# A recurrent layer: the low part of the state per column, and another order of VectorE's work in a step

## The chip, the cores and the metric

The kernel runs on one core of a Trainium2 chip. The metric is the device time of one launch in microseconds, as the median of several runs.

## The reference

The program is a graph network with two layers. In the first, after a graph attention and a linear attention, an LSTM runs over the 1,250 nodes as one sequence with a state of 512; this is the part the change touches.

```python
def step(carry, x_t):
    h_prev, c_prev = carry
    combined = jnp.concatenate((x_t, h_prev), axis=1)
    f_t = jax.nn.sigmoid(combined @ W_f + b_f)
    i_t = jax.nn.sigmoid(combined @ W_i + b_i)
    c_tilde = jnp.tanh(combined @ W_c + b_c)
    c_t = f_t * c_prev + i_t * c_tilde
    o_t = jax.nn.sigmoid(combined @ W_o + b_o)
    h_t = o_t * jnp.tanh(c_t)
    return ((h_t, c_t), h_t)
_, hs = jax.lax.scan(step, (h0, c0), jnp.swapaxes(x, 0, 1))
```

## The kernel before

The state of 512 lies as four columns of 128 partitions; columns 0 and 1 are the first half (q = 0), columns 2 and 3 the second (q = 1). State and weights are split into a high and a low 16-bit part (`hp`, `w16`), so that TensorE's 16-bit products carry nearly 32-bit accuracy: `hp[..., 30]` is the high part, `hp[..., 31]` the low part. In each step TensorE computes the gates of the first half from all four columns, then those of the second; it starts on columns 0 and 1 as soon as they are there (`s_h[0]`), and takes columns 2 and 3 later (`s_h[1]`). VectorE transposes a half's products out of PSUM (L1860), adds the parts up (L1866), and does the gate arithmetic: terms (L1872), output gate (L1877), cell sum (L1883), high part (L1890), full product (L1891), low part (L1896). ScalarE does the tanh of the gates for both halves (L1736), then the tanh of the cell for both halves (L1741), and then copies the finished state into the sequence (L1746). Each engine works through its program in order; semaphores link them. The feed-forward work of the rows already done is threaded into the same steps for part of the sequence.

Of the kernel before, what the change touches and what calls it, by code (L numbers as in the profile page):

```python
# [11 lines left out]
ALU = mybir.AluOpType  # L12
# [5 lines left out]
N = 1250  # L18
# [1381 lines left out]
def on_act(i):  # L1400
    return (i < WO or i - LNF in (2, 3, 11, 12) or i - LNL in (2, 3)
            or (FF1 <= i < FF2 or i >= XIN) and i % 2 == 1)
# [21 lines left out]
def rows_and_lstm(g, d, x, h, acc, wo_w2, w1, columns, late, spare_rows, spare_column, scale, h_scale):  # L1424
# [7 lines left out]
    with ExitStack() as s0:  # L1432
        def sb(name, shape, dt=F32):
            return s0.enter_context(nc.sbuf_tensor(name, shape, dt))

        def sem(name):
            return s0.enter_context(g.semaphore(f"l_{name}"))
# [4 lines left out]
        hp = sb("l_hp", [P, 2, KC, 2 * SPREAD], F16)  # L1442
        z = sb("l_z", [P, 2, 8])
        th = sb("l_th", [P, KC, GATES + 1])
        terms = sb("l_terms", [P, KC, 2])
        go = sb("l_go", [P, KC])
        tc = sb("l_tc", [P, KC])
        full = sb("l_full", [P, 2, KC])
# [26 lines left out]
        def pair(name):  # L1475
            return [sem(f"{name}{q}") for q in range(2)]

        s_gates, s_turned, s_sum, s_tanh, s_terms, s_open, s_cell, s_tcell, s_full, s_h = [
            pair(n) for n in ("gates", "turned", "sum", "tanh", "terms", "open", "cell", "tcell", "full", "h")]
        s_kept, s_input, s_clean = sem("kept"), sem("input"), sem("clean")  # L1480
        row_pe, row_act, row_dve = sem("row_pe"), sem("row_act"), sem("row_dve")
        s_divided, s_high, s_packed, s_scaled, wx_in, w2_in = (sem("divided"), sem("high"), sem("packed"),
                                                        sem("scaled"), sem("wx_in"), sem("w2_in"))
# [12 lines left out]
        def packing(k, gate_n):  # L1496

            v = wh[:, k, :, :].rearrange("p a n -> p (a n)").rearrange(
                "p (a q r) -> p a q r", q=GATES, r=32)[:, :, gate_n, :]
            o = w16[:, :, k, :, :].rearrange("p a j (b q r) -> p a (j b) q r", q=GATES, r=32)[:, :, :, gate_n, :]  # L1500
            return v, o, scale[:, 0:1] if gate_n < 3 else scale[:, 1:2]
# [23 lines left out]
        def _(pe):  # L1525
# [81 lines left out]
            def rows(par, q, k, first=False, signal=None):  # L1607
                for half in range(2):
                    for v in range(2):
                        for j in range(4):  # L1610
                            mm = pe.matmul(banks[par][q][32 * j:32 * j + 32, 0:128],  # L1611
                                           hp[:, par, k, 30 - 30 * v:62 - 30 * v],
                                           w16[:, half, k, j, 256 * q + 128 * v:256 * q + 128 * v + 128],
                                           start=first and half == 0 and v == 0,
                                           stop=k == KC - 1 and half == 1 and v == 1)
                if signal is not None:
                    mm.then_inc(signal, 1)

            def unread(k):
                for j in range(4):  # L1620
                    pe.matmul(spare[32 * j:32 * j + 2, 0:512], w16[:, 0, k, j, 0:2], w16[:, 0, k, j, :],  # L1621
                              start=True, stop=True)

            def step(t, par, busy=False):
                pe.wait_ge(s_h[0], t + 1)
                rows(par, 0, 0, first=True)
                rows(par, 0, 1)
                rows(par, 1, 0, first=True)
                pe.wait_ge(s_h[1], t + 1)
                rows(par, 0, 2)  # L1630
                rows(par, 0, 3, signal=s_gates[0])
                rows(par, 1, 1)
                rows(par, 1, 2)
                rows(par, 1, 3, signal=s_gates[1])
                unread(0)
                if not busy:
                    unread(1)
                    unread(2)
# [46 lines left out]
        def _(act):  # L1685
# [37 lines left out]
            def lay_input(row, par):  # L1723
                act.activation(turn[:, par, :, :, 0:34:33].rearrange("p q g v -> p q v g"),  # L1724
                               row.rearrange("p (g q v) a -> p (a q) v g", g=GATES, q=2),
                               ACT.Copy).then_inc(s_input, 1)
# [6 lines left out]
            def step(t, par, row, c=0, i=None):  # L1733
                for q in range(2):
                    act.wait_ge(s_sum[q], t + 1)
                    act.activation(th[:, 2 * q:2 * q + 2, 1:],  # L1736
                                   z[:, q, :].rearrange("p (j m) -> p j m", m=GATES), ACT.Tanh,
                                   scale=2.0 ** -Z_BITS).then_inc(s_tanh[q], 1)
                for q in range(2):
                    act.wait_ge(s_cell[q], t + 1)  # L1740
                    act.activation(tc[:, 2 * q:2 * q + 2], th[:, 2 * q:2 * q + 2, 0], ACT.Tanh,  # L1741
                                   scale=0.5).then_inc(s_tcell[q], 1)
                lay_input(row, 1 - par)
                act.wait_ge(s_full[1], t + 1)
                column = slice(t, t + 1) if isinstance(t, int) else bass.ds(t, 1)
                act.activation(h[:, :, column].rearrange("p j a -> p (j a)"), full[:, par, :],  # L1746
                               ACT.Copy).then_inc(s_kept, 1)
                if i is not None and on_act(i):
                    rows_step(c, i)

            act.preload_act_table(ACT.Tanh)
            for i in range(STEPS):
                if on_act(i):
                    rows_step(0, i)
                if WO <= i < WO + M16:
                    v, o, s = packing(*divmod(i - WO, GATES))
# [24 lines left out]
        def _(dve):  # L1781
# [81 lines left out]
            def add_up(t, par, q):  # L1863
                dve.wait_ge(s_turned[q], t + 1)
                three = turn[:, par, q, :, :].rearrange("p g (v e) -> p v g e", e=SPREAD)[:, :, :, 0:3]
                dve.tensor_reduce(z[:, q, :].rearrange("p (v g) -> p v g", g=GATES), three, AX.X,  # L1866
                                  ALU.add).then_inc(s_sum[q], 1)
# [7 lines left out]
            def open_gate(t, q):  # L1875
                two = slice(2 * q, 2 * q + 2)
                dve.scalar_tensor_tensor(go[:, two], th[:, two, 3], 1.0, half_h[:, :], ALU.add,  # L1877
                                         ALU.mult).then_inc(s_open[q], 1)

            def cell_sum(t, q):  # L1880
                two = slice(2 * q, 2 * q + 2)
                dve.wait_ge(s_terms[q], t + 1)
                dve.scalar_tensor_tensor(th[:, two, 0], terms[:, two, 0], 0.5, terms[:, two, 1], ALU.mult,  # L1883
                                         ALU.add).then_inc(s_cell[q], 1)

            def high(t, par, q):
                two = slice(2 * q, 2 * q + 2)
                dve.wait_ge(s_tcell[q], t + 1)
                dve.wait_ge(s_open[q], t + 1)
                dve.tensor_tensor(hp[:, 1 - par, two, 30], go[:, two], tc[:, two], ALU.mult)  # L1890
                dve.tensor_tensor(full[:, par, two], go[:, two], tc[:, two], ALU.mult).then_inc(s_full[q], 1)  # L1891

            def low(t, par, q):
                two = slice(2 * q, 2 * q + 2)
                dve.wait_ge(s_full[q], t + 1)
                dve.tensor_tensor(hp[:, 1 - par, two, 31], full[:, par, two], hp[:, 1 - par, two, 30],  # L1896
                                  ALU.subtract).then_inc(s_h[q], 1)

            def step(t, par, c=0, i=None):
                to_columns(t, par, 0)  # L1900
                add_up(t, par, 0)
                to_columns(t, par, 1)
                cell_terms(t, 0)
                open_gate(t, 0)
                add_up(t, par, 1)
                cell_sum(t, 0)
                cell_terms(t, 1)
                high(t, par, 0)
                cell_sum(t, 1)
                low(t, par, 0)  # L1910
                open_gate(t, 1)
                high(t, par, 1)
                low(t, par, 1)
                if i is not None and on_dve(i):
                    rows_step(c, i)

# [9 lines left out]
            for i in range(STEPS):  # L1926
                if on_dve(i):
                    rows_step(0, i)
                if WO <= i < WO + M16:
                    v, o, s = packing(*divmod(i - WO, GATES))  # L1930
# [9 lines left out]
            g.link(dve, dve.memset(th[:, :, :], 0.0))  # L1940
            dve.memset(turn[:, :, :, :, :], 0.0).then_inc(s_clean, 1)
            g.link(dve, dve.memset(hp[:, 1, :, :], 0.0))
            dve.memset(hp[:, 0, 0:2, :], 0.0).then_inc(s_h[0], 1)
            dve.memset(hp[:, 0, 2:4, :], 0.0).then_inc(s_h[1], 1)
            for c in range(1, CHUNKS):
                a = (c - 1) * W
                for t in range(a - 2 if a else 0, a):
# [8 lines left out]
            with dve.Fori(a + W, N, 2) as t:  # L1956
                step(t, 0)
                step(t + 1, 1)
            dve.wait_ge(s_h[1], N + 1)
            dve.wait_ge(s_kept, N)  # L1960
            dve.scalar_tensor_tensor(x[:, :, 0:N], h[:, :, 0:N], h_scale[:, 1:2], x[:, :, 0:N], ALU.mult, ALU.add)

# [520 lines left out]
```

## Time and profile before

| quantity | value |
|---|---|
| median of 3 runs | 6895.16 us (6894.08 to 6904.81) |
| the profiled execution's own time | 6902.15 us |
| its span | 6900.4 us |
| TensorE busy | 5358.4 us (78%) |
| VectorE busy | 3852.3 us (56%) |
| ScalarE busy | 1917.1 us (28%) |
| recurrent products (L1611), x160000 | 2499.2 us, idle before them 826.7 us for L1896 most |
| transposes (L1860), x2500 | 792.0 us, 317 ns each, idle before them 1212.9 us for L1611 most |
| granted clock, 4500 to 5500 us | 1.00 |

The busy shares are means over the whole program; in the steps of the recurrence no engine is busy throughout. The column of idle time shows that: TensorE waits for VectorE's low part, and VectorE for TensorE's products. 160,000 products are 128 for each of 1,250 steps, and each of VectorE's operations occurs twice in a step, once for each half. The times of single instructions overlap on VectorE: one may start before its predecessor has ended, if it does not need its result.

### The profile page before, as it was taken

What the parts mean: (1) busy time and instruction counts of PE and PEld (TensorE: products, weight loads), DVE (VectorE), ACT (ScalarE), POOL (GpSimd) and SP (SyncE); (2) the same over time, 40 slices, a digit from 0 to 9 for tenths busy, and PEclk for the clock granted to TensorE, in tenths of its full rate; (3) what the DMA queues carried; (4) which work ended last, traced back from release to release, by engine and by line L of the source; (5) the groups of instructions that cost most, each with busy time, mean ns of one, the idle gap of its engine ahead of it and who ended that gap; (6) DMA issues with size and microseconds to landing.
All of it is one profiled execution on the core that took longest, in us unless ns stands there. A gap on an engine that the chain in (4) does not pass through costs nothing. (4 is left out here: it accounts for less than half of the span.)

```text
span 6900.4 us, 407849 instructions
## 1 busy us (share of the span) xinstructions
PE 5358.4 (78%) x179409; PEld 3656.3 (53%) x179409; DVE 3852.3 (56%) x22435; ACT 1917.1 (28%) x8979; POOL 676.9 (10%) x716
## 2 busy tenths in 40 slices
PE   1567957788877788777887778877777777977798
PEld 1223424466655566556665556665555555543445
DVE  6304766656666666666666666666666666562111
ACT  1102008723333333333333333333333332101011
POOL 0622425300000000000000000000000000540000
PEclk7789979899999999999999999999999999997799
DMA  2113546401000000000000000100000000220100
GB/s 75 66 57 87 134 108 181 143 11 29 20 0 0 8 27 25 0 0 6 28 26 0 0 0 26 30 3 0 0 0 0 0 0 36 81 61 25 49 0 16
DMA packets 165412, 234.35 MB, mean 34 GB/s; under 512 B 89741, under 2 KB 128269, under 8 KB 161050
## 3 DMA queue, kind: packets, MB, share of 16 engines
q0 software_dynamic: 41952, 116.33, 6.2%
q1 hardware_dynamic: 123066, 112.80, 5.3%
q8 instruction: 243, 3.98, 0.2%
q14 instruction: 151, 1.24, 0.1%
HBM read 216.51 MB, written 12.55 MB: 33 GB/s over the span
## 5 line engine op out<-in xcount | busy, mean ns | idle before, releaser
L1611 PE MATMUL l_bank<-l_w,l_hp 128*32 128x128 f16 x160000 | 2499.2, 220 | 826.7 <-DVE l_hp L1896 782.6
L1611 PEld LDWEIGHTS l_bank<-l_w,l_hp 128*32 128x32 f16 x160000 | 2259.7, 97 | 1441.3 <-DVE l_hp L1896 1371.2
L1860 DVE STREAM_TRANSPOSE agg<-l_bank 128x128 f32<-128x128 f32 x2500 | 792.0, 317 | 1212.9 <-PE l_bank L1611 1044.2
L1736 ACT ACTIVATE l_th<-l_z 128x8 f32<-128x8 f32 x2500 | 523.8, 210 | 2187.9 <-DVE l_z L1866 2187.9
L1621 PE MATMUL l_spare<-l_w 128*2 128x512 f16 x12312 | 889.5, 379 | 17.6 <-issue 17.6
L2081 POOL DMA_INDIRECT ga_rows<-r_table,dst_t x176 | 167.2, 950 | 4672.4 <-DMA r_table<-c_r 4544.1
L1741 ACT ACTIVATE l_tc<-l_th 128x2 f32<-128x2 f32 x2500 | 490.4, 196 | 464.7 <-DVE l_th L1883 464.7
L1872 DVE SCALAR_TENSOR_TENSOR l_terms<-l_th 128x4 f32<-128x4 f32 x2500 | 356.4, 143 | 256.7 <-ACT l_th L1736 256.7
L1890 DVE TENSOR_TENSOR l_hp<-l_go,l_tc 128x2 f16<-128x2 f32 x2500 | 422.0, 169 | 132.2 <-ACT l_tc L1741 1.4
L1866 DVE TENSOR_REDUCE l_z<-agg 128x8 f32<-128x24 f32 x2500 | 447.0, 179 | 42.5
L1896 DVE TENSOR_TENSOR l_hp<-l_full,l_hp 128x2 f16<-128x2 f32 x2500 | 422.3, 169 | 44.1 <-DVE l_full L1891 0.6
L1891 DVE TENSOR_TENSOR l_full<-l_go,l_tc 128x2 f32<-128x2 f32 x2500 | 384.2, 154 | 1.3 <-issue 1.3
L1883 DVE SCALAR_TENSOR_TENSOR l_th<-l_terms 128x2 f32<-128x2 f32 x2500 | 383.3, 153 | 1.1 <-issue 1.1
L1877 DVE SCALAR_TENSOR_TENSOR l_go<-l_th,l_half_h 128x2 f32<-128x2 f32 x2500 | 379.3, 152 | 0.1
L1746 ACT ACTIVATE xn<-l_full 128x4 f32 (+1 forms) x1250 | 261.8, 209 | 314.0 <-DVE l_full L1891 314.0
L1621 PEld LDWEIGHTS l_spare<-l_w 128*2 128x2 f16 x12312 | 261.1, 84 | 130.6 <-issue 22.4
L1289 PE MATMUL at_bank<-at_rows,at_onehot 128*128 128x512 f32 x352 | 207.5, 673 | 103.3 <-DVE at_rows L1262 55.8
L1724 ACT ACTIVATE agg<-l_xp 128x16 f32 (+1 forms) x1251 | 278.7, 223 | 0.2 <-issue 0.2
L2367 PE MATMUL e_y<-e_hid,e_w 128*128 128x512 f32 (+1 forms) x576 | 221.1, 539 | 0.0
L2396 DVE TENSOR_TENSOR e_masked<-e_h,e_m_all 128x512 f32<-128x512 f32 (+1 forms) x72 | 39.9, 596 | 322.3 <-PE e_h L2352 322.3
L1554 PE MATMUL l_row_bank<-l_xp,w 128*128 128x256 f32 x704 | 198.1, 408 | 19.6 <-ACT l_xp L1703 10.3
L931 PE MATMUL sm_q_bank<-q_sb,sm_spread 128*128 x352 | 182.4, 626 | 26.3 <-DVE sm_k_rows L1035 19.6
(432 smaller groups left out, 5144.0 us busy)
## 6 DMA issues: line engine op xcount, KB each, us to landing
w<-in_g_W SPq DMA_DIRECT2D x128, 128.0 KB, 2.1
w<-in_l_Wx SPq DMA_DIRECT2D x128, 128.0 KB, 2.1
keys<-in_src_by_tile SPq DMA_DIRECT2D x7, 1344.0 KB, 6.6
e_w<-in_e_W SPq DMA_DIRECT2D x2, 4096.0 KB
wh<-in_l_Wh SPq DMA_DIRECT2D x1, 4096.0 KB, 17.5
late<-in_l_Wh SPq DMA_DIRECT2D x1, 4096.0 KB
late<-in_l_Wx SPq DMA_DIRECT2D x1, 4096.0 KB, 12.9
w<-in_g_Wo SPq DMA_DIRECT2D x32, 128.0 KB, 2.3
```

The costliest lines, as they stand in the source:

```text
L1611: mm = pe.matmul(banks[par][q][32 * j:32 * j + 32, 0:128], hp[:, par, k, 30 - 30 * v:62 - 30 * v], w16[:, half, k, j, 256 * q + 128 * v:25 ...
L1621: pe.matmul(spare[32 * j:32 * j + 2, 0:512], w16[:, 0, k, j, 0:2], w16[:, 0, k, j, :], start=True, stop=True)
L1736: act.activation(th[:, 2 * q:2 * q + 2, 1:], z[:, q, :].rearrange("p (j m) -> p j m", m=GATES), ACT.Tanh, scale=2.0 ** -Z_BITS).then_inc(s ...
L1741: act.activation(tc[:, 2 * q:2 * q + 2], th[:, 2 * q:2 * q + 2, 0], ACT.Tanh, scale=0.5).then_inc(s_tcell[q], 1)
L1860: dve.transpose(turn[:, par, q, :, 1:33], banks[par][q][:, 0:128].rearrange("p (m r) -> p m r", r=32)).then_inc(s_turned[q], 1)
L1866: dve.tensor_reduce(z[:, q, :].rearrange("p (v g) -> p v g", g=GATES), three, AX.X, ALU.add).then_inc(s_sum[q], 1)
L1872: dve.scalar_tensor_tensor(terms[:, two, :], th[:, two, 1:3], 1.0, th[:, two, 0:GATES + 1:GATES], ALU.add, ALU.mult).then_inc(s_terms[q], 1)
L1877: dve.scalar_tensor_tensor(go[:, two], th[:, two, 3], 1.0, half_h[:, :], ALU.add, ALU.mult).then_inc(s_open[q], 1)
L1883: dve.scalar_tensor_tensor(th[:, two, 0], terms[:, two, 0], 0.5, terms[:, two, 1], ALU.mult, ALU.add).then_inc(s_cell[q], 1)
L1890: dve.tensor_tensor(hp[:, 1 - par, two, 30], go[:, two], tc[:, two], ALU.mult)
L1891: dve.tensor_tensor(full[:, par, two], go[:, two], tc[:, two], ALU.mult).then_inc(s_full[q], 1)
L1896: dve.tensor_tensor(hp[:, 1 - par, two, 31], full[:, par, two], hp[:, 1 - par, two, 30], ALU.subtract).then_inc(s_h[q], 1)
```

## The change

The low part is now computed straight from the two factors, as one product and subtraction for each column, instead of from the stored full product for two columns. The full product is formed once in a step for all four columns, at the end, for ScalarE's copy alone. `s_h[q]` counts each column, and TensorE waits for column 0 alone ahead of its first group. On VectorE the first half's cell sum now stands ahead of the second half's `add_up`, and the first half's high part ahead of the second's terms. ScalarE's order is as it was.

```diff
             def step(t, par, busy=False):
-                pe.wait_ge(s_h[0], t + 1)
+                pe.wait_ge(s_h[0], t * 2 + 1)
                 rows(par, 0, 0, first=True)
+                pe.wait_ge(s_h[0], t * 2 + 2)
                 rows(par, 0, 1)
                 rows(par, 1, 0, first=True)
-                pe.wait_ge(s_h[1], t + 1)
+                pe.wait_ge(s_h[1], t * 2 + 2)
                 rows(par, 0, 2)
...
-                act.wait_ge(s_full[1], t + 1)
+                act.wait_ge(s_full, t + 1)
...
-                dve.tensor_tensor(hp[:, 1 - par, two, 30], go[:, two], tc[:, two], ALU.mult)
-                dve.tensor_tensor(full[:, par, two], go[:, two], tc[:, two], ALU.mult).then_inc(s_full[q], 1)
-
-            def low(t, par, q):
-                two = slice(2 * q, 2 * q + 2)
-                dve.wait_ge(s_full[q], t + 1)
-                dve.tensor_tensor(hp[:, 1 - par, two, 31], full[:, par, two], hp[:, 1 - par, two, 30],
-                                  ALU.subtract).then_inc(s_h[q], 1)
+                dve.tensor_tensor(hp[:, 1 - par, two, 30], go[:, two], tc[:, two], ALU.mult).then_inc(s_half[q], 1)
+
+            def low(t, par, q, v):
+                one = slice(2 * q + v, 2 * q + v + 1)
+                dve.wait_ge(s_half[q], t + 1)
+                dve.scalar_tensor_tensor(hp[:, 1 - par, one, 31], tc[:, one], go[:, one], hp[:, 1 - par, one, 30],
+                                         ALU.mult, ALU.subtract).then_inc(s_h[q], 1)
+
+            def keep(t, par):
+                dve.tensor_tensor(full[:, par, :], go[:, :], tc[:, :], ALU.mult).then_inc(s_full, 1)
 
             def step(t, par, c=0, i=None):
                 to_columns(t, par, 0)
@@
                 to_columns(t, par, 1)
                 cell_terms(t, 0)
                 open_gate(t, 0)
+                cell_sum(t, 0)
                 add_up(t, par, 1)
-                cell_sum(t, 0)
+                high(t, par, 0)
                 cell_terms(t, 1)
-                high(t, par, 0)
+                low(t, par, 0, 0)
                 cell_sum(t, 1)
-                low(t, par, 0)
+                low(t, par, 0, 1)
                 open_gate(t, 1)
                 high(t, par, 1)
-                low(t, par, 1)
+                low(t, par, 1, 0)
+                low(t, par, 1, 1)
+                keep(t, par)
```

## Rows read from the trace of the kernel before

**Rows 1.** Timeline, one step, to the second cell sum: start us, duration us, engine, line.

```profile
3504.65 0.12 DVE L1872 SCALAR_TENSOR_TENSOR l_terms<-l_th 128x4 f32<-128x4 f32 x1
...
3504.76 0.18 DVE L1866 TENSOR_REDUCE l_z<-agg 128x8 f32<-128x24 f32 x1
...
3505.08 0.19 ACT L1741 ACTIVATE l_tc<-l_th 128x2 f32<-128x2 f32 x1
...
3505.30 0.17 DVE L1890 TENSOR_TENSOR l_hp<-l_go,l_tc 128x2 f16<-128x2 f32 x1
...
3505.45 0.16 DVE L1883 SCALAR_TENSOR_TENSOR l_th<-l_terms 128x2 f32<-128x2 f32 x1
```

**Rows 2.** Timeline, the same step: the two low parts and TensorE's products.

```profile
3505.57 0.17 DVE L1896 TENSOR_TENSOR l_hp<-l_full,l_hp 128x2 f16<-128x2 f32 x1
...
3505.80 1.97 PE L1611 MATMUL l_bank<-l_w,l_hp 128*32 128x128 f16 x128 [0.17 <-DVE l_hp L1896]
...
3506.18 0.17 DVE L1896 TENSOR_TENSOR l_hp<-l_full,l_hp 128x2 f16<-128x2 f32 x1
```

More of the change, by code:

```diff
@@ L1476, in pair @@
             return [sem(f"{name}{q}") for q in range(2)]
-        s_gates, s_turned, s_sum, s_tanh, s_terms, s_open, s_cell, s_tcell, s_full, s_h = [
-            pair(n) for n in ("gates", "turned", "sum", "tanh", "terms", "open", "cell", "tcell", "full", "h")]
-        s_kept, s_input, s_clean = sem("kept"), sem("input"), sem("clean")
+        s_gates, s_turned, s_sum, s_tanh, s_terms, s_open, s_cell, s_tcell, s_half, s_h = [
+            pair(n) for n in ("gates", "turned", "sum", "tanh", "terms", "open", "cell", "tcell", "half", "h")]
+        s_full, s_kept, s_input, s_clean = sem("full"), sem("kept"), sem("input"), sem("clean")
         row_pe, row_act, row_dve = sem("row_pe"), sem("row_act"), sem("row_dve")
@@ L1942, in _ @@
             g.link(dve, dve.memset(hp[:, 1, :, :], 0.0))
-            dve.memset(hp[:, 0, 0:2, :], 0.0).then_inc(s_h[0], 1)
-            dve.memset(hp[:, 0, 2:4, :], 0.0).then_inc(s_h[1], 1)
+            for q in range(2):
+                for j in (2 * q, 2 * q + 1):
+                    dve.memset(hp[:, 0, j, :], 0.0).then_inc(s_h[q], 1)
             for c in range(1, CHUNKS):
@@ L1958, in _ @@
                 step(t + 1, 1)
-            dve.wait_ge(s_h[1], N + 1)
+            dve.wait_ge(s_h[1], 2 * N + 2)
             dve.wait_ge(s_kept, N)
```

## The prediction

> Where the change acts, the kernel is bound by one loop of waits that is run 1,250 times: TensorE's 128 products, VectorE's and ScalarE's short gate arithmetic, and the next state back to TensorE. One step takes about 3.41 us, with TensorE at the full clock. TensorE began 0.06 us after the first low part ended (3505.74) and runs 1.97 us, so the second half's products close the loop [rows 2].
>
> What moves. The cell sum now stands ahead of the second half's gate sum. It needs the terms, done at 3504.77, so it starts at about 3504.80, and the gate sum slips from 3504.76 to about 3504.87 [rows 1]. ScalarE's program still puts the second half's gate tanh ahead of the first half's cell tanh, so the cell tanh moves by the same 0.11 and ends about 3505.38. The first high part starts at 3505.41 instead of 3505.30 [rows 1]. Without the full product between, and with one column, the low part starts some 0.21 behind it instead of 0.27 [rows 1, 2]: 3505.62 for 3505.57. TensorE starts about 0.05 later.
>
> The second half is worse. Its terms are now behind the high part, its cell sum behind the terms and one low part: about 3505.69 for 3505.45 [rows 1]. Cell tanh, high part and low parts follow 0.24 later, since two one-column low parts cost as much as the full product and one low part. The second state is done at 3506.59 for 3506.35 [rows 2]. TensorE has 48 products (0.74 us) to do ahead of it, until 3506.54: of slack there was 0.14, so about 0.10 is lost.
>
> Sum: 0.04 us a step if my issue gaps are all pessimistic, 0.10 as reckoned; likeliest 0.09, or 1,250 x 0.09 = 112 us. The full product moved to the end costs nothing, as VectorE idles there.
>
> The strongest way to the other side: the cell sum slips in without moving the gate sum, the low part per column is short enough, and TensorE starts 0.04 us earlier with no second stall: 6,845 us.
>
> I predict 7,005 us, range 6,945 to 7,065; faster 0.07, within 0.2% 0.06, slower 0.87.

## The result

The kernel after takes 7308.32 us in the median, the kernel before 6902.99 us beside it: a ratio of 1.0588 with a 95% interval of 1.0576 to 1.0599. The change costs about 405 us. The granted clock was 1.00, the level of 2.4 GHz, in the stretch of 5000 to 5500 us in both kernels, so the clock is not what differs.

Three groups of the page of the kernel before, then four of the kernel after (busy us, mean ns of one, then the idle time before them and what ended most of it):

```profile
L1611 PE MATMUL l_bank<-l_w,l_hp 128*32 128x128 f16 x160000 | 2499.2, 220 | 826.7 <-DVE l_hp L1896 782.6
...
L1890 DVE TENSOR_TENSOR l_hp<-l_go,l_tc 128x2 f16<-128x2 f32 x2500 | 422.0, 169 | 132.2 <-ACT l_tc L1741 1.4
...
L1896 DVE TENSOR_TENSOR l_hp<-l_full,l_hp 128x2 f16<-128x2 f32 x2500 | 422.3, 169 | 44.1 <-DVE l_full L1891 0.6
```

```profile
L1611 PE MATMUL l_bank<-l_w,l_hp 128*32 128x128 f16 x160000 | 2703.5, 220 | 1025.5 <-DVE l_hp L1896 918.1
...
L1861 DVE STREAM_TRANSPOSE agg<-l_bank 128x128 f32<-128x128 f32 x2500 | 791.9, 317 | 996.6 <-PE l_bank L1611 823.5
...
L1896 DVE SCALAR_TENSOR_TENSOR l_hp<-l_tc,l_go,l_hp 128x1 f16<-128x1 f32 x5000 | 967.9, 219 | 44.4 <-DVE l_hp L1891 0.5
...
L1891 DVE TENSOR_TENSOR l_hp<-l_go,l_tc 128x2 f16<-128x2 f32 x2500 | 420.6, 168 | 593.2 <-ACT l_tc L1742 463.1
```

TensorE's products had 826.7 us of idle time before them in the kernel before and have 1025.5 now, and their busy time rose from 2499.2 to 2703.5 though no product was added: where the products pause, the record of the group runs on over the pause (below, 128 products are one row of 2.23 us, for 1.97 before). The new low part (L1896) takes 219 ns and occurs four times in a step; the old one took 169 ns and occurred twice. The high part (L1890 before, L1891 after) had 132.2 us of idle time before it, 1.4 of them put down to ScalarE's cell tanh, and now has 593.2, with 463.1 put down to it.

The first and the last gate sum bound the recurrence, and put the whole loss there. They (L1866, now L1867) start at 1438.2 and 5799.5 us before, at 1436.2 and 6199.9 us after: 4361.3 us against 4763.7, a difference of 402.4 where the spans differ by 400.0.

The timeline of one step of the kernel after, in a stretch without row work (start us, duration us, engine, line, and in brackets the idle time before it):

```profile
5201.92 0.32 DVE L1861 STREAM_TRANSPOSE agg<-l_bank 128x128 f32<-128x128 f32 x1 [0.67 <-PE l_bank L1611]
...
5202.59 0.32 DVE L1861 STREAM_TRANSPOSE agg<-l_bank 128x128 f32<-128x128 f32 x1
5202.83 0.12 DVE L1873 SCALAR_TENSOR_TENSOR l_terms<-l_th 128x4 f32<-128x4 f32 x1
...
5202.99 0.16 DVE L1884 SCALAR_TENSOR_TENSOR l_th<-l_terms 128x2 f32<-128x2 f32 x1
5203.07 0.17 DVE L1867 TENSOR_REDUCE l_z<-agg 128x8 f32<-128x24 f32 x1
5203.27 0.21 ACT L1737 ACTIVATE l_th<-l_z 128x8 f32<-128x8 f32 x1 [0.58 <-DVE l_z L1867]
5203.39 0.19 ACT L1742 ACTIVATE l_tc<-l_th 128x2 f32<-128x2 f32 x1
5203.61 0.17 DVE L1891 TENSOR_TENSOR l_hp<-l_go,l_tc 128x2 f16<-128x2 f32 x1 [0.37 <-ACT l_tc L1742]
5203.69 0.16 DVE L1873 SCALAR_TENSOR_TENSOR l_terms<-l_th 128x4 f32<-128x4 f32 x1
5203.81 0.22 DVE L1896 SCALAR_TENSOR_TENSOR l_hp<-l_tc,l_go,l_hp 128x1 f16<-128x1 f32 x1
5203.95 0.16 DVE L1884 SCALAR_TENSOR_TENSOR l_th<-l_terms 128x2 f32<-128x2 f32 x1
5204.02 0.22 DVE L1896 SCALAR_TENSOR_TENSOR l_hp<-l_tc,l_go,l_hp 128x1 f16<-128x1 f32 x1
5204.09 0.68 PEld L1611 LDWEIGHTS l_bank<-l_w,l_hp 128*32 128x32 f16 x48 [1.41 <-DVE l_hp L1896]
5204.09 2.23 PE L1611 MATMUL l_bank<-l_w,l_hp 128*32 128x128 f16 x128 [0.90 <-DVE l_hp L1896]
...
5204.41 0.17 DVE L1891 TENSOR_TENSOR l_hp<-l_go,l_tc 128x2 f16<-128x2 f32 x1
5204.61 0.35 DVE L1896 SCALAR_TENSOR_TENSOR l_hp<-l_tc,l_go,l_hp 128x1 f16<-128x1 f32 x2
...
5205.01 1.13 PEld L1611 LDWEIGHTS l_bank<-l_w,l_hp 128*32 128x32 f16 x80 [0.25 <-DVE l_hp L1896]
...
5205.70 0.32 DVE L1861 STREAM_TRANSPOSE agg<-l_bank 128x128 f32<-128x128 f32 x1 [0.67 <-PE l_bank L1611]
```

The same in the kernel before: the products of one step up to the first transpose, and then from the second transpose to the last low part of the next step. The view ends at 5204.5 us and shows only the first 76 of that step's products. The columns are the same:

```profile
5200.04 1.97 PE L1611 MATMUL l_bank<-l_w,l_hp 128*32 128x128 f16 x128 [0.79 <-DVE l_hp L1896]
...
5200.42 0.17 DVE L1896 TENSOR_TENSOR l_hp<-l_full,l_hp 128x2 f16<-128x2 f32 x1
...
5201.39 0.32 DVE L1860 STREAM_TRANSPOSE agg<-l_bank 128x128 f32<-128x128 f32 x1 [0.81 <-PE l_bank L1611]
...
5202.06 0.32 DVE L1860 STREAM_TRANSPOSE agg<-l_bank 128x128 f32<-128x128 f32 x1
...
5202.42 0.18 DVE L1866 TENSOR_REDUCE l_z<-agg 128x8 f32<-128x24 f32 x1
...
5203.11 0.15 DVE L1883 SCALAR_TENSOR_TENSOR l_th<-l_terms 128x2 f32<-128x2 f32 x1
...
5203.30 0.20 ACT L1741 ACTIVATE l_tc<-l_th 128x2 f32<-128x2 f32 x1 [0.37 <-DVE l_th L1883]
5203.31 0.15 DVE L1877 SCALAR_TENSOR_TENSOR l_go<-l_th,l_half_h 128x2 f32<-128x2 f32 x1
...
5203.46 1.24 PE L1611 MATMUL l_bank<-l_w,l_hp 128*32 128x128 f16 x76 [0.80 <-DVE l_hp L1896]
5203.57 0.17 DVE L1890 TENSOR_TENSOR l_hp<-l_go,l_tc 128x2 f16<-128x2 f32 x1
...
5203.84 0.17 DVE L1896 TENSOR_TENSOR l_hp<-l_full,l_hp 128x2 f16<-128x2 f32 x1
```

A step took 3.41 us before, from TensorE's start to its next start (5200.04 to 5203.46, and 3.41 over many steps); after, the first transposes are 3.78 us apart (5201.92 to 5205.70). The two transposes of a step are 0.67 us apart in both kernels. Two things make the 0.37, and each is read as one difference:

- **The later start.** TensorE starts 1.50 us behind the second transpose (5204.09 less 5202.59), for 1.39 before (5203.46 less 5202.06 gives 1.40, the median over 200 steps 1.39): 0.11 us more.
- **The stall.** After 48 weight loads TensorE's weight side is idle for 0.25 us and then does the other 80, released by the last low part. From TensorE's start to the first transpose it takes 1.61 us (5205.70 less 5204.09) for 1.35 (5201.39 less 5200.04): 0.26 us more.

### The profile page after: what moved, and what is told of

It reads as the page before. It is cut to its first block and busy times, and to the rows that moved or that the text cites. A ratio compares the mean times of both kernels' runs of the same rounds, so it can differ in the third digit from the quotient of the medians.

```text
span 7300.4 us, 410223 instructions
## 1 busy us (share of the span) xinstructions
PE 5560.6 (76%) x179409; PEld 3659.9 (50%) x179409; DVE 4270.2 (58%) x23687; ACT 1919.1 (26%) x8979; POOL 680.0 (9%) x716
## 5 line engine op out<-in xcount | busy, mean ns | idle before, releaser
L1611 PE MATMUL l_bank<-l_w,l_hp 128*32 128x128 f16 x160000 | 2703.5, 220 | 1025.5 <-DVE l_hp L1896 918.1
L1896 DVE SCALAR_TENSOR_TENSOR l_hp<-l_tc,l_go,l_hp 128x1 f16<-128x1 f32 x5000 | 967.9, 219 | 44.4 <-DVE l_hp L1891 0.5
L1891 DVE TENSOR_TENSOR l_hp<-l_go,l_tc 128x2 f16<-128x2 f32 x2500 | 420.6, 168 | 593.2 <-ACT l_tc L1742 463.1
L1867 DVE TENSOR_REDUCE l_z<-agg 128x8 f32<-128x24 f32 x2500 | 437.2, 175 | 42.6
L1884 DVE SCALAR_TENSOR_TENSOR l_th<-l_terms 128x2 f32<-128x2 f32 x2500 | 397.4, 159 | 0.0
L1878 DVE SCALAR_TENSOR_TENSOR l_go<-l_th,l_half_h 128x2 f32<-128x2 f32 x2500 | 378.8, 152 | 0.0
L852 POOL DMA_INDIRECT sm_k_rows<-k_table,dst_t x176 | 166.7, 947 | 369.5 <-DVE dst_t L993 188.4
```

The source lines that it names most:

```text
L1611: mm = pe.matmul(banks[par][q][32 * j:32 * j + 32, 0:128], hp[:, par, k, 30 - 30 * v:62 - 30 * v], w16[:, half, k, j, 256 * q + 128 * v:25 ...
L1896: dve.scalar_tensor_tensor(hp[:, 1 - par, one, 31], tc[:, one], go[:, one], hp[:, 1 - par, one, 30], ALU.mult, ALU.subtract).then_inc(s_h[ ...
```

## The experiments

Each was timed in three rounds beside the kernel before. "Step" is the period in the stretch of 5000 to 5500 us; start and stall are the two differences above, read in the same way from each trace. "Done at" is the end of the second half's last awaited low part, counted from TensorE's start; with the staged wait it is that of column 2, which TensorE awaits first. Start, stall and "done at" are read from single steps and can be off by 0.01 us. The kernels with the low part per column also have TensorE's three waits, and those with the new low part have the full product at the end of the step. The granted clock was 1.00 in that stretch in all eight.

| kernel | median us | ratio (95%) | step us | start | stall | done at |
|---|---|---|---|---|---|---|
| before | 6903 to 6907 | 1 | 3.41 | 0 | 0 | 0.55 |
| after | 7308.32 | 1.0588 (1.0576 to 1.0599) | 3.78 | 0.11 | 0.26 | 0.87 |
| order alone | 7150.29 | 1.0351 (1.0334 to 1.0368) | 3.63 | 0.11 | 0.11 | 0.73 |
| low part per column alone | 7102.13 | 1.0278 (1.0258 to 1.0297) | 3.59 | -0.02 | 0.20 | 0.80 |
| after, cell sum back | 7173.46 | 1.0387 (1.0369 to 1.0404) | 3.66 | -0.01 | 0.26 | 0.87 |
| after, high part back | 7227.37 | 1.0468 (1.0451 to 1.0486) | 3.71 | 0.10 | 0.20 | 0.81 |
| after, staged second wait | 7173.73 | 1.0387 (1.0369 to 1.0404) | 3.65 | 0.10 | 0.14 | 0.75 |
| low part split, plain subtraction | 6989.55 | 1.0122 (1.0105 to 1.0138) | 3.48 | -0.01 | 0.07 | 0.68 |

### Order alone

```diff
                 open_gate(t, 0)
-                add_up(t, par, 1)
                 cell_sum(t, 0)
-                cell_terms(t, 1)
+                add_up(t, par, 1)
                 high(t, par, 0)
-                cell_sum(t, 1)
+                cell_terms(t, 1)
                 low(t, par, 0)
+                cell_sum(t, 1)
                 open_gate(t, 1)
```

> The kernel before with the order of VectorE's step alone changed: cell sum 0 ahead of the second gate sum, high part and full product 0 ahead of the second terms, low part 0 ahead of cell sum 1. The low parts are one subtraction for two columns as before, and TensorE's waits are as before. Theory A (the order is the main cause: it moves cell sum 1, and with it the second half's state, by 0.31 us, past the end of TensorE's 48 products): a step of 3.64 to 3.68 us for 3.41 in the stretch without row work, and about 7,200 us. Theory B (the low part per column, of 0.22 us each with a scalar read per partition, is the main cause): the step rises by the gate sum's 0.11 at most, to 3.50, about 7,020 us.

Measured: 7150.29 us and a step of 3.63 us. The step is 0.01 us under theory A's range, the total 50 us less than it gave. In the traces, 1,081 of the 1,249 periods between first transposes are below 3.43 us in the kernel before, and these grow by 0.22 us each, 240 us in all; the other 168 add 8. So the order costs 243 us by itself, and theory B, which allowed it 3.50 us and 7,020 at most, is refuted. The timeline of this kernel shows both parts:

```profile
5204.45 0.32 DVE L1860 STREAM_TRANSPOSE agg<-l_bank 128x128 f32<-128x128 f32 x1
...
5204.85 0.16 DVE L1883 SCALAR_TENSOR_TENSOR l_th<-l_terms 128x2 f32<-128x2 f32 x1
5204.93 0.17 DVE L1866 TENSOR_REDUCE l_z<-agg 128x8 f32<-128x24 f32 x1
...
5205.81 0.16 DVE L1883 SCALAR_TENSOR_TENSOR l_th<-l_terms 128x2 f32<-128x2 f32 x1
...
5205.95 0.68 PEld L1611 LDWEIGHTS l_bank<-l_w,l_hp 128*32 128x32 f16 x48 [1.41 <-DVE l_hp L1896]
...
5206.51 0.17 DVE L1896 TENSOR_TENSOR l_hp<-l_full,l_hp 128x2 f16<-128x2 f32 x1
```

The gate sum starts 0.48 us behind the transpose for 0.36 before, and the second cell sum 1.36 for 1.05: that one moved by 0.31 us, as in the kernel after (5203.95 less 5202.59). The low part ends at 5206.68, 0.73 us behind TensorE's start.

### The low part per column alone

```diff
                 open_gate(t, 0)
-                cell_sum(t, 0)
                 add_up(t, par, 1)
-                high(t, par, 0)
+                cell_sum(t, 0)
                 cell_terms(t, 1)
-                low(t, par, 0, 0)
+                high(t, par, 0)
                 cell_sum(t, 1)
+                low(t, par, 0, 0)
                 low(t, par, 0, 1)
                 open_gate(t, 1)
```

(against the kernel after)

> The kernel after with VectorE's order of before: second gate sum ahead of cell sum 0, second terms ahead of high part 0, cell sum 1 ahead of the low parts 0. Low part per column, full product at the end and TensorE's three waits stay. Theory A (order): low parts per column alone fit into the slack that the second half has, a step of 3.39 to 3.45 us, 6,880 to 6,950 us, same as before. Theory B (the slow low parts): most of the loss stays, a step of 3.6 or more, over 7,150 us. Theory C (TensorE's extra wait within its first 48 products breaks the chain of its weight loads): a step longer by a stall after the first 16 products.

Measured: 7102.13 us, a step of 3.59 us. Theory A, that the order is the main cause and the low parts ride in the slack, is refuted: the new low parts, with the full product at the end and TensorE's third wait, cost 195 us by themselves. Theory B's bounds were missed as well, since more than half of the loss is gone. TensorE shows no pause after its first 16 products (48 weight loads in 0.68 us, as in the other kernels), so theory C has nothing for it. The timeline:

```profile
5204.79 0.35 DVE L1896 SCALAR_TENSOR_TENSOR l_hp<-l_tc,l_go,l_hp 128x1 f16<-128x1 f32 x2
5204.89 0.20 ACT L1742 ACTIVATE l_tc<-l_th 128x2 f32<-128x2 f32 x1 [0.33 <-DVE l_th L1884]
...
5205.06 0.15 DVE L1878 SCALAR_TENSOR_TENSOR l_go<-l_th,l_half_h 128x2 f32<-128x2 f32 x1
5205.06 0.68 PEld L1611 LDWEIGHTS l_bank<-l_w,l_hp 128*32 128x32 f16 x48 [1.29 <-DVE l_hp L1896]
...
5205.31 0.17 DVE L1891 TENSOR_TENSOR l_hp<-l_go,l_tc 128x2 f16<-128x2 f32 x1
5205.51 0.35 DVE L1896 SCALAR_TENSOR_TENSOR l_hp<-l_tc,l_go,l_hp 128x1 f16<-128x1 f32 x2
```

Two low parts take 0.35 us together, so 0.13 lies between their starts (0.35 less 0.22). The output gate (L1878) stands behind such a pair and starts 0.27 us behind the pair's start. The high part then starts 0.22 us after the cell tanh has ended (5205.09): here it waits for the output gate, not for ScalarE.

### One part of the order undone at a time

The kernel after with the first cell sum back behind the gate sum:

```diff
-                cell_sum(t, 0)
                 add_up(t, par, 1)
+                cell_sum(t, 0)
```

> The kernel after with one thing undone: cell sum 0 stands again behind the second gate sum. Theory A: the gate sum returns by 0.11 us, all that follows with it, and the second half stays late: a step of 3.66 to 3.68 us for 3.78, about 7,180 us. If the early cell sum were the whole cause, the step would fall to 3.4 and the time to 6,900 us.

Measured: 7173.46 us, a step of 3.66 us, as expected. The later start is gone (-0.01), the stall is whole (0.26). So the cell sum's place costs 135 us (7308.32 less 7173.46), and all of it through the start.

The kernel after with the second terms ahead of the first high part:

```diff
-                high(t, par, 0)
                 cell_terms(t, 1)
-                low(t, par, 0, 0)
+                high(t, par, 0)
                 cell_sum(t, 1)
+                low(t, par, 0, 0)
                 low(t, par, 0, 1)
```

> The kernel after with one thing undone: the second terms ahead of high part 0 again, and cell sum 1 ahead of the low parts 0; cell sum 0 stays ahead of the gate sum. Theory A: cell sum 1 returns by 0.26 us, the second half's state is there before TensorE has done its 48 products, no second stall, and only the later start of 0.10 stays: a step of 3.50 to 3.53 us, about 7,030 us. Theory B (the cost of the low parts themselves): a step of 3.65 or more, over 7,150 us.

Measured: 7227.37 us, a step of 3.71 us, where theory A expected 3.50 to 3.53 and about 7,030. The step and the total lie in theory B's bounds. The place of the high part, with that of the second cell sum, costs 81 us, not some 270. VectorE's timeline shows why:

```profile
5205.06 0.16 DVE L1884 SCALAR_TENSOR_TENSOR l_th<-l_terms 128x2 f32<-128x2 f32 x1
5205.17 0.35 DVE L1896 SCALAR_TENSOR_TENSOR l_hp<-l_tc,l_go,l_hp 128x1 f16<-128x1 f32 x2
5205.43 0.16 DVE L1878 SCALAR_TENSOR_TENSOR l_go<-l_th,l_half_h 128x2 f32<-128x2 f32 x1
5205.69 0.17 DVE L1891 TENSOR_TENSOR l_hp<-l_go,l_tc 128x2 f16<-128x2 f32 x1
```

The cell sum did come early, but the output gate waits behind the pair of low parts, and the high part starts 0.26 us behind the gate's start. My reckoning followed the cell tanh alone and left this second input of the high part out.

### A staged wait on TensorE

```diff
-                pe.wait_ge(s_h[1], t * 2 + 2)
+                pe.wait_ge(s_h[1], t * 2 + 1)
                 rows(par, 0, 2)
+                pe.wait_ge(s_h[1], t * 2 + 2)
                 rows(par, 0, 3, signal=s_gates[0])
```

(against the kernel after)

> The kernel after with one thing changed on TensorE: ahead of the products of column 2 it waits for the low part of column 2 alone, and for that of column 3 only ahead of the products of column 3. VectorE's program stays as it is. If the loss of the second half is TensorE's stall before column 2, with VectorE's last low part as the release, the stall shortens by the 0.13 us that lie between the starts of the last two low parts: a step of 3.63 to 3.67 us for 3.78, about 7,150 us. If something else closes the step (VectorE's own occupancy, ScalarE), the time stays at 7,300 us.

Measured: 7173.73 us, a step of 3.65 us, for about 7,150 and 3.63 to 3.67 expected. The stall falls from 0.26 to 0.14 with VectorE's program untouched, close to the 0.13 between the two low parts' starts. So the stall in front of the second half's columns is on the path, and the last low part is what ends it.

### The low part split, without the scalar operand

```diff
-            def low(t, par, q):
-                two = slice(2 * q, 2 * q + 2)
+            def low(t, par, q, v):
+                one = slice(2 * q + v, 2 * q + v + 1)
                 dve.wait_ge(s_full[q], t + 1)
-                dve.tensor_tensor(hp[:, 1 - par, two, 31], full[:, par, two], hp[:, 1 - par, two, 30],
+                dve.tensor_tensor(hp[:, 1 - par, one, 31], full[:, par, one], hp[:, 1 - par, one, 30],
...
-                low(t, par, 0)
+                low(t, par, 0, 0)
+                low(t, par, 0, 1)
...
-                low(t, par, 1)
+                low(t, par, 1, 0)
+                low(t, par, 1, 1)
```

(against the kernel before; TensorE's waits as in the kernel after)

> The kernel before with the low part of a half split into two one-column subtractions from the stored full product (tensor minus tensor, no operand read as one scalar per partition), low parts 0 behind cell sum 1; TensorE's three waits as in the kernel after; VectorE's order and the full products as before. Theory A (the scalar operand makes the low part slow): an operation takes 0.15 to 0.17 us and the next starts 0.07 to 0.08 behind it, the second state is there within the slack of 0.14 or hardly past it, a step of 3.41 to 3.48 us, 6,910 to 6,980 us. Theory B (one column at a time is slow in itself, whatever the operands): 0.22 us an operation, 0.13 between starts, a step of 3.58 or more, over 7,100 us as with the new low parts alone.

Measured: 6989.55 us, a step of 3.48 us. The group of the low part, from the groups of 5000 to 5500 us, and a step's timeline:

```profile
L1897 DVE TENSOR_TENSOR l_hp<-l_full,l_hp 128x1 f16<-128x1 f32 x576 | 66.9, 159 | 5.0
```

```profile
5202.88 0.23 DVE L1897 TENSOR_TENSOR l_hp<-l_full,l_hp 128x1 f16<-128x1 f32 x2
5202.96 0.20 ACT L1742 ACTIVATE l_tc<-l_th 128x2 f32<-128x2 f32 x1 [0.37 <-DVE l_th L1884]
5203.03 0.15 DVE L1878 SCALAR_TENSOR_TENSOR l_go<-l_th,l_half_h 128x2 f32<-128x2 f32 x1
...
5203.10 2.04 PE L1611 MATMUL l_bank<-l_w,l_hp 128*32 128x128 f16 x128 [0.79 <-DVE l_hp L1897]
5203.29 0.17 DVE L1891 TENSOR_TENSOR l_hp<-l_go,l_tc 128x2 f16<-128x2 f32 x1
...
5203.55 0.23 DVE L1897 TENSOR_TENSOR l_hp<-l_full,l_hp 128x1 f16<-128x1 f32 x2
```

An operation takes 159 ns, for 219 of the new low part, and two of them 0.23 us, so 0.07 between starts for 0.13. So theory B is refuted: one column at a time is not slow in itself; the form that the change uses, scalar-tensor-tensor with one value per partition read as the scalar, is. Which trait of that form costs the 60 ns was not varied alone; scalar-tensor-tensor with constants for scalars took 152 to 159 ns on two columns (L1878 and L1884 in the kernel after), and the plain subtraction has the same 16-bit operand and output, so these rows point to the value per partition. The total was expected at 6,980 at most and is 6989.55: the step lost 0.07 us, at the upper bound, because the slack is smaller than I held it to be.

## Why the prediction was wrong

The direction was right: slower. The size was not: 7,005 us was forecast with a range to 7,065, and 7308.32 was measured. The main cause of the measured outcome is that the second half's state is ready 0.87 us after TensorE has begun the step, for 0.55 before; TensorE stalls 0.26 us for it in each step, and it begins 0.11 us later too. With VectorE's order alone changed the kernel took 7150.29 us, with the new low parts alone (with the full product at the end and TensorE's three waits) 7102.13 us, with both 7308.32, against 6903 to 6907 before: 243 and 195 us more, 405 together. Neither is the cause by itself; both push the same state later. The step of the prediction that failed is the cost of the low parts and, with it, the slack that it set against them.

- **What closes the loop: right.** The forecast said that TensorE's products, the short gate arithmetic and the way back to TensorE are one loop run 1,250 times, of 3.41 us. From its first to its last gate sum the recurrence grew by 402.4 us, and the whole span by 400.0.
- **The gate sum slips by 0.11 us, since the cell sum waits for its terms: right.** The second gate sum started 0.48 us behind the second transpose for 0.36. With the cell sum alone put back behind it in the changed kernel, the kernel took 7173.46 us, 135 us less, and TensorE's start returned.
- **TensorE starts 0.05 us later: half the size.** The start of the first low part was as forecast, 0.20 us behind the high part's for 0.21. But I gave it the duration of the old one, 0.17 us, and it took 0.22. The start moved by 0.11.
- **The second half's state comes 0.24 us later: mis-sized; it was 0.42.** From the second transpose to the end of the last low part it was 1.95 us before and 2.37 after. I priced a low part as any other short operation, 0.07 to 0.08 us ahead of the next one. The new form, a fused product and subtraction on one column, holds VectorE for 0.13: one of them ahead of the second cell sum made that 0.31 late for 0.24, and the last pair took 0.35 us in all. The sentence that failed is that two one-column low parts cost as much as the full product and one low part: from the start of the second high part to the end of the last low part it is 0.44 us before (5203.57 to 5204.01) and 0.55 after (5204.41 to 5204.96). With the low part split in two plain subtractions in the kernel before, and TensorE's waits as in the kernel after, an operation took 159 ns instead of 219, and the kernel 6989.55 us, 86 more than before, which is under half of the 195.
- **The second half's state may come 0.14 us later without loss: mis-sized; that slack was about 0.06.** I counted until TensorE's first 48 products were done, at 0.74 us by their share of the 1.97. The two times named, 3506.54 for the products and 3506.35 for the state, are 0.19 apart and not 0.14; the prediction does not say what it took off. What waits is the weight load, since the state is the operand that TensorE loads, and the 48 loads are done at 0.68 us; a low part has to end some 0.06 ahead of that. In five kernels the state that TensorE awaits was done at 0.68, 0.73, 0.75, 0.80 and 0.87 us after TensorE's start, and the stall was 0.07, 0.11, 0.14, 0.20 and 0.26 us: each time about what lies beyond 0.61. In the kernel before it is done at 0.55. The Trainium skill says on the page "TensorE: Matmul & The Clock Gate", under "Architectural detail: the array is 16× 32×32, not 1× 128×128", that TensorE's queue can pull weight loads ahead of products in flight. The trace agrees: the 48 loads end at 0.68 us, ahead of the 0.74 reckoned for the products.
- **The full product at the end costs nothing: right for the plain steps, as far as the trace shows.** It starts after the last low part has started (at 5204.87 us, for 0.16), and VectorE is idle for 0.67 us ahead of the next transpose. It was not moved alone.
- **The way to a gain, with the gate sum unmoved and TensorE 0.04 us earlier: not taken.** The gate sum moved by 0.11 us, and TensorE started later.

The sum forecast 0.04 to 0.10 us a step, and it was 0.37. Of the missing 0.27, 0.18 are the low parts' cost, 0.08 the slack (0.42 less 0.24, and 0.14 less 0.06). 1,250 times 0.37 would be 462 us, and 405 were measured. The traces show where the rest went: of the 1,249 periods between first transposes, 1,081 are below 3.43 us in the kernel before, and these grow by 0.366 us each, 395.5 us in all. The other 168, nearly all of them among the steps that carry row work, take 4.00 us on average before and 4.04 after, so that they add only 7. Which of their waits took up the new delay was not traced.

That TensorE's stall is on the path was shown from its own side: when, in the changed kernel, it waited for column 2 alone ahead of column 2's products, with VectorE's program unchanged, the kernel took 7173.73 us instead of 7308.32.

## What to carry to other kernels

Before an operation is replaced by a fused one, take the fused form's duration and the distance to the next start from a row of the same form; here the full product left the path, but each low part took 219 ns instead of the 159 of a plain subtraction of the same size, and kept the next operation off for 0.13 us instead of 0.07. Where a consumer takes its input in portions, reckon when it will ask for the second portion by its first action on it (here the weight load), and compare both portions with the move: the early start was lost by 0.11 us, the later portion by 0.42. The Trainium skill advises on the page "VectorE: DVE Perf Modes", under "Rules for kernel authors", not to fuse chained operations for speed, and to minimise the number of operations rather than of semaphores. The runs agree: the fused form took the 219 ns, and the plain split, two short operations more in a step and an added wait of TensorE, cost 1.22%.

## What the runs showed of the hardware

- VectorE's scalar-tensor-tensor on one column with a value per partition as its scalar took 219 ns, with 0.13 us to the next start; the same instruction with constants for scalars on two columns took 152 to 159 ns, tensor-tensor on one column 159 ns, with 0.07 to the next start.
- The high part waits for the cell tanh and for the output gate. Where the tanh came well after the gate, the high part started 0.03 us after the tanh's end (with VectorE's order alone changed: 5202.58 to 5202.61). Elsewhere the second high part started 0.10 to 0.11 us after the gate's end, 0.25 to 0.26 after its start, whether the tanh had ended 0.22 us ahead of it (new low parts alone) or 0.06 (the kernel after); other operations that wait for VectorE's own result started 0.03 to 0.04 behind it. In the kernel before it is 0.26 as well (output gate at 5203.31, high part at 5203.57, tanh done at 5203.50, 0.04 us behind the gate's end), so there, too, the output gate of the second half seems to be what the high part waits for. Why this wait is dearer was not tried.
- An additional wait of TensorE within the first 48 products left no trace where its semaphore was up in time: those 48 weight loads took 0.68 us with it and without it.
